# Attention on TensorE in the same order in every slot, sampling on VectorE after every slot

## The edit

On TensorE, a slot was: scores, then both maximum matmuls, with the value products of two slots together in each odd slot, between scores and maximum. It is now in every slot: first maximum matmul, scores, second maximum matmul, then the value products of the slot two back. On VectorE, the sampling piece stood ahead of the slot's reductions in odd slots and behind them in even ones; it now stands behind them in every slot.

```diff
-    def max_chunks(self, pe, slot):
-
-        for run, item, t, j in self.chunks(slot):
+    def max_chunk(self, pe, slot, which):
+
+        for run, item, t, j in self.chunks(slot)[which:which + 1]:
...
     def tensor(self, pe, slot):
+        self.max_chunk(pe, slot, 0)
         if 0 <= slot < self.slots:
             self.weigh(pe, slot)
-        if slot % 2 == 0:
-            self.max_chunks(pe, slot)
-            self.turn_shift(pe, slot)
-        else:
-            for j in (slot - 3, slot - 2):
-                if 0 <= j < self.slots:
-                    self.sum_block(pe, j)
-            self.max_chunks(pe, slot)
-            self.turn_shift(pe, slot)
+        self.max_chunk(pe, slot, 1)
+        self.turn_shift(pe, slot)
+        if 0 <= slot - 2 < self.slots:
+            self.sum_block(pe, slot - 2)
...
             for slot in at.span():
-                if sa and slot % 2:
-                    sa.vector(dve, min(pieces(slot), upto))
                 at.vector(dve, slot)
-                if sa and slot % 2 == 0:
+                if sa:
                     sa.vector(dve, min(pieces(slot), upto))
```

## The computation

```python
k_list.append(_flow_warp(k_map[:, sl], off) * mask[:, None])      # layer 0: the sampling
v_list.append(_flow_warp(v_map[:, sl], off) * mask[:, None])
...
logits = jnp.einsum('bhqd,bhkd->bhqk', q, k) * scale              # layer 1: the attention
attn = jax.nn.softmax(logits, axis=-1)
ctx = jnp.einsum('bhqk,bhkd->bhqd', attn, v)
```

## Baseline

| | |
|---|---|
| median of 3 runs | 13181.21 us (13166.54 to 13183.32) |
| the profiled execution | 13126.13 us, span 13124.4 us |
| TensorE (PE) busy | 8205.9 us, 63% |
| VectorE (DVE) busy | 6238.3 us, 48% |
| ScalarE (ACT) busy | 2911.8 us, 22% |
| GpSimd (POOL) busy | 4796.8 us, 37% |

### Its profile

The page is one execution under the profiler, slowest core; times in us unless marked ns, Lnnn a source line. Parts: engine busy times, 40 slices in busy tenths (PEclk is TensorE's granted clock), DMA queues, the critical chain, the costliest instruction groups (busy, mean ns, idle before and its releaser), DMA issues. The chain is left out here.

```text
span 13124.4 us, 89689 instructions
## 1 busy us (share of the span) xinstructions
PE 8205.9 (63%) x30870; PEld 4258.4 (32%) x30870; DVE 6238.3 (48%) x9530; ACT 2911.8 (22%) x3741; POOL 4796.8 (37%) x4768
## 2 busy tenths in 40 slices
PE   7833336316663666656676656666666979995595
PEld 3522223113331333323333322233232434443363
DVE  7734345334553555545565544455455646641102
ACT  2100001101220122211222221122122425550121
POOL 1045555564446444444454444444454000000102
PEclk9965557657886787877888877778777989997697
DMA  3654444333323333233233223422332121114313
GB/s 120 214 192 138 149 131 135 92 102 123 90 74 115 108 90 88 81 106 93 91 93 96 81 83 120 130 86 87 117 96 88 42 71 41 53 37 103 107 65 100
DMA packets 659418, 1321.10 MB, mean 101 GB/s; under 512 B 170519, under 2 KB 404908, under 8 KB 641808
## 3 DMA queue, kind: packets, MB, share of 16 engines
q0 software_dynamic: 229632, 631.22, 15.8%
q1 hardware_dynamic: 410960, 609.38, 15.1%
q10 hardware_dynamic: 18432, 75.51, 1.4%
HBM read 1012.82 MB, written 303.22 MB: 100 GB/s over the span
## 5 line engine op out<-in xcount | busy, mean ns | idle before, releaser
L666 POOL DMA_INDIRECT sa_slot<-s_table,sa_rec x4608 | 4605.6, 999 | 5526.6 <-DVE sa_vals L764 2895.7
L1398 DVE TENSOR_REDUCE a_chunk_max<-a_max 128x1 f32<-128x512 f32 x4096 | 2630.4, 685 | 2937.6 <-PE a_max L1282 1063.8
L1351 ACT ACTIVATE a_p<-a_s 128x1024 f32<-128x1024 f32 x2048 | 2089.2, 1024 | 4565.9 <-PE a_s L1315 2399.0
L1282 PE MATMUL a_max<-a_k,a_q 96*128 96x512 f32 x4096 | 1869.1, 516 | 1846.0 <-DVE a_chunk_max L1398 1322.4
L1328 PE MATMUL a_ctx<-a_p,a_v 128*64 128x512 f32 x8192 | 2143.3, 647 | 163.7 <-issue 163.6
L1282 PEld LDWEIGHTS a_max<-a_k,a_q 96*128 96x128 f32 x4096 | 772.0, 206 | 3371.6 <-DVE a_chunk_max L1398 1730.1
L1315 PE MATMUL a_s<-a_q,a_k 98*128 98x512 f32 x4096 | 1431.3, 435 | 51.8 <-ACT a_p L1351 35.0
L823 PE MATMUL sa_sums<-keep_ident,sa_vals 128*128 128x128 f32 x4608 | 787.4, 324 | 854.1 <-DVE sa_vals L764 446.6
L823 PEld LDWEIGHTS sa_sums<-keep_ident,sa_vals 128*128 128x128 f32 x4608 | 686.0, 170 | 985.7 <-issue 486.8
L1328 PEld LDWEIGHTS a_ctx<-a_p,a_v 128*64 128x64 f32 x8192 | 540.4, 145 | 1234.2 <-issue 1214.3
L1315 PEld LDWEIGHTS a_s<-a_q,a_k 98*128 98x128 f32 x4096 | 777.2, 204 | 209.3 <-ACT a_p L1351 73.6
(11 more groups left out here) (205 smaller groups left out, 5554.6 us busy)
## 6 DMA issues: line engine op xcount, KB each, us to landing
sa_slot<-s_table,sa_rec POOLq DMA_INDIRECT x4608
s_table<-t_rows ACTq DMA_DIRECT2D x64, 1024.0 KB, 7.5
a_q<-s_q SPq DMA_DIRECT2D x160, 384.0 KB
s_part<-a_o SPq DMA_DIRECT2D x160, 256.0 KB, 2.0
t_qwin<-s_dwq SPq DMA_DIRECT2D x64, 512.0 KB
t_kvwin<-s_dwkv SPq DMA_DIRECT2D x64, 386.0 KB
a_o<-s_part SPq DMA_DIRECT2D x96, 256.0 KB, 2.7
a_k<-s_k SPq DMA_DIRECT2D x16, 1536.0 KB, 9.7
```

The lines of the kernel that those rows point to most:

```text
L666: pool.indirect_dma_start(out=self.slot[g][:, k, :, :, :].rearrange("p c a n -> p (c a n)"), out_offset=None, in_=self.s["table"][n // TIL ...
L1282: pe.matmul(self.bank(pe, item), self.q[run.n % self.QR][0:3 * HD, t * P:(t + 1) * P], self.k[run.head % self.KR][0:3 * HD, at:at + CHUNK] ...
L1351: act.activation(self.p[slot % P_SLOTS][:, :], self.ps_s[slot % 2], ACT.Exp, scale=float(HD) ** -0.5).then_inc(self.exped, 1)
L1398: dve.tensor_reduce(self.chunk_max[:, t, j:j + 1], self.ps_max[item % n], AX_X, ALU.max).then_inc(self.max_got[item % n], 1)
```

## Expected

No engine was full in sampling stages; TensorE waited ahead of maximum matmuls. Gains of 150 and 35 us less 25 gave 160 per 1,000, over about 7,000 us 1,120 us: 12,100 us, between 11,550 and 12,800.

## On the chip

Slower: a run takes 0.65% more time than it did.

| | before | after |
|---|---|---|
| median | 13181.83 us (10 runs) | 13269.39 us (10 runs) |
| ratio | | 1.0065, 95% interval 1.0051 to 1.0078 |
| the profiled execution, its span | 13124.4 us | 13221.3 us |
| seven attention stages with sampling | 6,702 us | 6,753 us |
| last attention stage, no sampling | 1,031 us | 1,078 us |

The kernel became slower by 88 us, 0.65%. The stage times are worked out from the traces, from a stage's first maximum matmul to its last value product. About half of the 97 us between the two profiles lies in the last stage, which has no sampling, and which the forecast had called idle ground.

The account below looks back on a forecast made before the run.

Parts of the forecast that it names:

- idle ground: Stage without sampling, TensorE busy 0.95 of the time: gains nothing and may lose 30 us to waits at run ends.
- the forecast gain of 1,120 us: Attention stages with sampling: a net 160 us saved in each 1,000, over about 7,000 us.
- TensorE stands still for 255 us in 1,000: Ahead of maximum matmuls in sampling stages: each bank gets most of a slot to be emptied, saving 150 us per 1,000.
- The 7,000 us over which the gain was counted: Time of some 1,600 of the 2,048 slots, those with sampling, at about 4.2 us a slot.
- The granted clock rises from 0.82 halfway to 0.99: TensorE in sampling stages: less idle time raises its clock, saving about 35 us of 700 busy.
- Products of a new run wait 1.5 us at about 16 run ends in 1,000 us: Value products starting one slot sooner wait for VectorE's or ScalarE's last read of the old sum, costing 25 us.
- The strongest way to a slower time: Run ends and VectorE's fixed order stall TensorE 0.2 us more every slot, 13,500 us; chance of slower 0.11.

## Looking back

### Why the prediction was wrong

The forecast was 12,100 us from 13,181; measured were 13,269 us. Two things have to be kept apart: why the forecast gain of 1,120 us was not there, and what made the kernel 88 us slower. A slot is the work on one block of 128 keys against 1,024 queries, a run the slots of one head and block of queries, and a gather is an indirect DMA that GpSimd issues for the sampling.

**The main cause of the measured 88 us** is that the value products were taken out of their pairs. With the rest of the change kept and the products of two slots together again, the kernel took 12,955 us, 314 us less than the changed kernel and 1.8% less than the one before. Two things make the 314 us. The first product of a run now came one slot sooner, while the last read of the old sum was still to come: with products three slots back instead of two the kernel took 13,050 us, 219 us less. Against the kernel before, where such waits existed too, they grew from 65 to 167 us in the sampling stages and from 36 to 41 us in the last. And the passage between products of half the array's width and full-width matmuls came in every slot: 2.15 us a slot in undisturbed stretches of the stage without sampling, against 1.97 with the products paired and 2.02 in the kernel before. 0.13 us a slot more than before, over the 448 slots of that stage, is 58 us, enough for the 47 us that it lost, most slots being undisturbed. The rest of the change, scores between the maxima and VectorE's new order, together with the pair's place at the end of the odd slot, is worth 226 us, as that kernel stands at 12,955 us against 13,181. Within it, VectorE's new order is a loss at least where the products are unpaired: with its old order alone put back the kernel took 13,142 us, 127 us less than after the change. How it acts, and what it does with the products paired, is open.

**TensorE stands still for 255 us in 1,000 because pairs of maxima follow each other and then two sampling pieces; some 60% goes.** This is the step that failed. 255 us is the sum of a few long stops and many short waits, and it was read as if every slot had its share. In the seven sampling stages 1,539 of 2,093 us of idle time were in stops over 3 us, and they stayed at 1,507 us. They belong to gather bursts (36 gathers, one each 1.25 us): from 10 us into an unbroken burst on, VectorE and ScalarE went on late after TensorE's matmuls, some by over 25 us, then TensorE waited for them, and the row names VectorE since it is the last link. With the gathers left out the kernel of before took 9,584 us and had no such stop; with all gathers, but a wait for the landing after every nine (2.3 us in the median), it took 11,366 us and had 34 us of them. What remained for the order of the matmuls was small: waits under 1 us fell from 290 to 139 us, while those of 1 to 3 us grew from 264 to 461. With the gathers left out of both kernels the sampling stages took 4,562 us in the old order and 4,553 in the new one. A look at how the idle time is spread, or at the timeline around one long stop, would have shown it. The 7,000 us over which the gain was counted were 6,702, which is a small matter beside this.

**The granted clock rises from 0.82 halfway to 0.99, and matmuls shorten.** Measured: 0.82 again, and the idle time stayed too. That the two go together holds: without gathers, with TensorE busy 463 of 500 us, the granted clock was 0.98.

**Products of a new run wait 1.5 us at about 16 run ends in 1,000 us.** Right in kind: TensorE's waits of up to 3 us ahead of products grew by 102 us in the sampling stages, where 25 us in each 1,000 had made 175. In the last stage, where 30 us were forecast, they grew by 5 (36 to 41 us). Set against a gain of 1,120 us that wasn't there it looked like small change; one more slot of distance, which removes nearly all of these waits, old and new, was worth 219 us.

**The passage to and from half-width products** was not in the sum at all. The last stage of the trace of before has a hint of it: the weight load of the first maximum matmul behind the products begins only with its matmul (both at 11,210.98 us), while that of the scores begins 0.23 us ahead of its own (11,207.27 and 11,207.50).

**The strongest way to a slower time: run ends, and VectorE's fixed order of two reductions and then a piece, stall TensorE, 0.2 us a slot, 13,500 us.** The two named parts are among those that the runs found, at 219 and 127 us; what scores between the maxima gain stood against them. That VectorE's order acts by the stall named no run shows: waits under 1 us, where a stall in every slot would lie, fell.

### What to carry to other kernels

Sort the idle time of an engine by the length of its gaps before putting a price on a reordering; a wait that the profile lays on engine A may begin at an engine that A waits for, so follow it until an engine is found that was busy. Keep matmuls of one shape of the array together, and keep the first accumulation of a new run away from the last read of the old one. Where GpSimd issues long runs of indirect DMAs beside work of the other engines, try letting each group land before the next is issued.

### What was not expected of the hardware

In an unbroken burst of indirect DMAs, one each 1.25 us, VectorE and ScalarE went on in time behind TensorE's matmuls for 10 us, and then late, some by over 25 us: of 255 slots whose scores ended in the first 10 us of a burst none had an exponential over 3 us late, of 106 at 25 to 40 us 96 had. Behind the last gather of one burst of the kernel before (at 6,457.2 us) the trace has six semaphore increments of TensorE within 0.25 us; five or six stand so close after 37 of the 69 bursts of the sampling stages, and nowhere in the kernel without gathers. In the last stage, which has no gathers, six such increments take 1.5 us at least, which speaks for held signals and against held matmuls. But the profile only models the ends of matmuls, so this is not shown, nor is what held them. A wait for the landing after every nine DMAs, 2.3 us in the median, removed 98% of the long stops, with more bytes moved per second than before (126 against 94 GB/s, in windows of 500 us of stages with sampling).
